# Two token lists, a slot plan and a first expert split made one stage earlier, in a decoder layer's expert stage

## The chip, the cores and the metric

One core of a Trainium2 chip runs the whole kernel in one launch. The metric is the device time of an execution in microseconds (us), the median of the runs; the profile is one further execution, and its positions are us from the start of its span. TensorE is called PE here, VectorE DVE, ScalarE ACT, GpSimd POOL, SyncE SP, as in the profile.

## The reference, cut to what matters

A decoder layer on 1792 tokens (16 sequences of 112) of width 512: self-attention, cross-attention, and a mixture of experts. Only the last part is touched:

```python
x = x + _L0_ffn_ref(_layernorm(x), ...)

def _L0_ffn_ref(hidden_states, classifier_w, e_score_correction_bias, gate_w, up_w, down_w):
    logits = einsum('bsh,eh->bse', x, classifier_w)      # 12 experts
    probs = softmax(logits)
    _, idx = top_k(probs + e_score_correction_bias, 2)   # two choices for each token
    rw = take_along_axis(probs, idx) * 1.5
    w_full = sum(one_hot(idx, 12) * rw[..., None])
    # experts 0 to 7 are real: silu(x gate) * (x up), times down (512 -> 256 -> 512)
    out = einsum('bse,bseh->bsh', w_full[..., :8], expert_out)
    # experts 8 to 11 return x itself
    out = out + x * sum(w_full[..., 8:], keepdims=True)
```

## The kernel before, in words

The layer is a row of stages, each a block with its own program for every engine; the engines meet at the end of a stage. Two stages matter.

**The output stage** (`cross_output`, named out in the profile) walks over 14 tiles of 128 tokens. For each tile PE multiplies by the output weights in three passes of split fp32 (48 products of 512 columns), DVE adds the residual, normalizes (with POOL for the root) and routes: `route` finds the two choices, `locate` (L1670 on) turns counts of earlier tokens into two places in a list, `dest_i`. POOL then writes the 128 token numbers into the list `tokens` in DRAM by two indirect DMAs, one for each choice (`scatter`, L1547 to L1553). Expert e's list is the region from 2048 e on; choices of experts 8 to 11 go to dump rows behind. Both choices write one list, under one semaphore, and each scatter waits until the one ahead of it has landed (L1551). A tile's scatters stand two to three tiles behind its products, so behind the last tile five are left: the second of tile 11, and both of tiles 12 and 13 (L1579 to L1582), then a wait for the last landing (L1583). The list is filled with zeros at the stage's start by a DMA of SP (L1507).

**The expert stage** (`experts`, named ffn) works on 21 slots of 256 list entries, each two units of 128 tokens, so 42 units. The plan (DVE, L2587 to L2603) turns the token counts `run` into tiles for each expert, and these into the expert of each slot (`who_i`) and its place in the list (`where_i`). SP loads the eight experts' weights one after the other, each load waiting for the landing of the one before (L2377 to L2380; 1.5 MB each). For each slot:

- ACT reads `where_i` and loads the slot's 256 list entries, 1 KB, from DRAM, two slots ahead (`load_list`, L2556 on);
- POOL (`prepare`, L2393 on) waits for them, copies them to `row_i`, and gathers the two units' rows of normalized tokens by two indirect DMAs; then it makes the low half of the slot's gate and up weights (L2411), while ACT makes the high halves (`split`, L2506) and DVE the low half of the down weights (L2609);
- PE's `step` i transposes unit i+1 (L2445), multiplies unit i by gate and up, transposes the activations of unit i-1 and multiplies unit i-2 by down. The transposes of unit i+1 stand ahead of the products of unit i in PE's order, so a late gather stops PE.

A slot's list load stands at the end of ACT's `step` of four units earlier, behind the copy of a finished unit (`copy_y`). At the start of the stage ACT waits for the plan (L2565), loads the lists of slots 0 and 1, then splits slot 0's weights and turns the first unit. At the end the 28 results are gathered, added and stored.

The functions that the diff touches follow.

Of the kernel before, what the change touches and what calls it, by code (L numbers as in the profile page):

```python
# [7 lines left out]
F32 = mybir.dt.float32  # L8
F32R = mybir.dt.float32r
# [10 lines left out]
P = 128  # L20
# [1384 lines left out]

def cross_output(nc, oT, ahead_of, res, router, keep):
# [4 lines left out]
    with ctx:  # L1411
# [30 lines left out]
        acc, oh, place, weight, run, rows_n, tokens = keep  # L1442
# [33 lines left out]
        scattered = ev('tokens_listed', 2, 0, 16)  # L1476
# [9 lines left out]
        def _(sp):  # L1486
# [20 lines left out]
            sp.dma_start(tokens.rearrange('(p n) o -> p (n o)', p=P), fill[:, :]).then_inc(list_ready, 16)  # L1507
# [12 lines left out]
        def _(pool):  # L1520
# [26 lines left out]
            def scatter(t, c, par):  # L1547
                if c == 0:
                    wait(pool, p_step, t, 4)
                if c or not isinstance(t, int) or t:  # L1550
                    wait(pool, scattered, t, c - 1)  # L1551
                carry(pool, t, ticks)
                pool.indirect_dma_start(tokens, bass.IndirectOffsetOnAxis(ap=dest_i[par][:, c:c + 1], axis=0), id_i[par][:, :], None).then_inc(scattered.sem, 16)  # L1553
# [15 lines left out]
            pool.wait_ge(list_ready, 16)  # L1569
# [13 lines left out]
            wait(pool, scattered, TT - 1, 1)  # L1583

        @block.scalar
        def _(act):
# [35 lines left out]
            route(TT - 1)  # L1622

        @block.vector
        def _(dve):
# [44 lines left out]
            def locate(t, par):  # L1670
# [5 lines left out]
                if not isinstance(t, int) or t > 1:  # L1676
                    wait(dve, scattered, t, -3)
# [28 lines left out]
            locate(TT - 1, 1)  # L1706

# [573 lines left out]
def experts(nc, weights, acc, oh, place, weight, run, rows_n, tokens, rows_y, out):  # L2281
# [14 lines left out]
    with ctx:  # L2296
# [4 lines left out]
        w_hi = [sb(f"w_hi{i}", [P, WW], F32R) for i in range(2)]  # L2301
        w_lo = [sb(f"w_lo{i}", [P, WW], F32R) for i in range(2)]
# [10 lines left out]
        slot_i = sb("slot_i", [P, NS + 1], I32)  # L2313
        slot = sb("slot", [P, NS + 1])
        tiles = sb("tiles", [P, E])
        begin = sb("begin", [P, E])
        behind = sb("behind", [P, E, NS + 1])
        past = sb("past", [P, E, NS + 1])
        who = sb("who", [P, NS + 1])
        skip = sb("skip", [P, NS + 1])  # L2320
        where = sb("where", [P, NS + 1])
        who_i = sb("who_i", [P, NS + 1], I32)
        where_i = sb("where_i", [P, NS + 1], I32)
        list_i = sb("list_i", [P, NS, 2], I32)
# [10 lines left out]
        planned = ctx.sem("slots_planned")  # L2335
        plan_step = ctx.sem("plan_step")
        w_in = ctx.sem("weights_loaded")
        list_in = ev("lists_loaded", 1, step=16)
# [49 lines left out]
        def _(pool):  # L2388
            pool.iota(slot_i[:, :], pattern=[[1, NS + 1]], base=0, channel_multiplier=0).then_inc(id_ready, 1)
            identity(pool, ident[:, :], id_ready, 1)  # L2390
            pool.wait_ge(planned, 1)

            def prepare(h, i):  # L2393
# [3 lines left out]
                e = pool.value_load(who_i[0:1, bass.ds(s, 1)], min_val=0, max_val=E - 1)  # L2397
                wait(pool, list_in, s)
# [6 lines left out]
                for half in range(2):  # L2405
                    pool.indirect_dma_start(xg[2 * b + half][:, :], None, rows_n,
                                            bass.IndirectOffsetOnAxis(ap=row_i[b][:, half:half + 1], axis=0))\
                        .then_inc(x_in[2 * b + half].sem, 16)
                wait(pool, g_hi, s)
# [4 lines left out]
            with pool.Fori(0, NS // 2) as h:  # L2414
                prepare(h, 0)
                prepare(h, 1)
# [15 lines left out]
        def _(pe):  # L2432
            pe.wait_ge(id_ready, 3)
# [58 lines left out]
        def _(act):  # L2492
# [4 lines left out]
            def split(h, i, part):  # L2497

                s, b = h * 2 + i, i % 2
                e = act.value_load(who_i[0:1, bass.ds(s, 1)], min_val=0, max_val=E - 1)  # L2500
# [55 lines left out]
            def load_list(h, i):  # L2556
# [17 lines left out]
        def _(dve):  # L2574
# [10 lines left out]
            ROUND = RopeTables.ROUND  # L2585

            dve.wait_ge(id_ready, 1)  # L2587
            dve.tensor_copy(slot[:, :], slot_i[:, :])
            dve.tensor_scalar(tiles[:, :], run[:, :], 1.0 / ST, (ST - 1) / (2.0 * ST), ALU.mult, ALU.add)
            then(dve.memset(begin[:, :], 0.0))  # L2590
            then(dve.tensor_scalar(tiles[:, :], tiles[:, :], ROUND, ROUND, ALU.add, ALU.subtract))
            for e in range(1, E):
                then(dve.tensor_tensor(begin[:, e:e + 1], begin[:, e - 1:e], tiles[:, e - 1:e], ALU.add))
            then(dve.tensor_tensor(behind[:, :, :], over_heads(slot[:, :], E), along(begin[:, :], NS + 1), ALU.is_ge))

            dve.tensor_tensor(past[:, 1:E, :], behind[:, 1:E, :], along(tiles[:, 0:E - 1], NS + 1), ALU.mult)
            then(dve.tensor_reduce(who[:, :], behind[:, 1:E, :].rearrange("p e s -> p s e"), AX.X, ALU.add))
            then(dve.tensor_reduce(skip[:, :], past[:, 1:E, :].rearrange("p e s -> p s e"), AX.X, ALU.add))
            then(dve.tensor_tensor(skip[:, :], slot[:, :], skip[:, :], ALU.subtract))
# [65 lines left out]
def build(nc, x, ctxT, pos_ctx, pos_x, pos_rows, inv_freq, q_proj, wq_rotT, wkvaT, kv_ln, kv_b, woT, xwqT, xwkT, xwvT,  # L2665
# [36 lines left out]
    with ExitStack() as ctx:  # L2702
# [7 lines left out]
        with cross_out_w:  # L2710
            cross_output(nc, o2T, cross_out_w, x1, (clsT, bias), keep)
# [54 lines left out]
```

## Time and profile before

| | us |
|---|---|
| median of 3 runs | 2459.24 (2457.08 to 2464.03) |
| the profiled execution: its own time | 2460.55 |
| its span | 2458.8 |
| PE busy in the span | 2173.5 (88%) |
| DVE, ACT, POOL busy | 1405.2, 977.7, 896.4 |
| output stage's first instruction | 1926.2 |
| expert stage's first instruction | 2167.3 |
| first product of the expert stage | 2183.1 |

The profile names an instruction by its line, its engine, and out<-in by the program's tensors, with buffer numbers left out. An engine with a q (POOLq, ACTq, SPq) is its instruction queue: issues of DMAs, waits, register work. A row of the timeline has start, duration, engine, line and operation, and in brackets how long the engine was idle before it and what ended that.

### The profile page before, as it was taken

The page shows a single profiled execution, that of the slowest core. Times are in us where ns is not written, and L with a number is a line of the kernel's source. Part 1 is how long each engine was busy: PE and PEld are TensorE (multiplying, and loading weights), DVE is VectorE, ACT ScalarE, POOL GpSimd, SP SyncE. Part 2 cuts the span into 40 slices and gives each one's busy share as a digit, 9 for nine tenths or more (in the row PEclk, how much of TensorE's full clock was granted, in tenths as well). Part 3 has the DMA queues.
Part 4 walks back from the last instruction along what each step waited for, and adds up shares of the span by engine and source line. Part 5 has one row for each costly group of instructions (what it writes and reads, how often), then busy time and mean ns, then how long its engine had stood idle before and what let it go on. Part 6 is the DMA issues. An engine that isn't in the chain of part 4 may idle for free. (4 is left out here: it accounts for less than half of the span.)

```text
span 2458.8 us, 35777 instructions
## 1 busy us (share of the span) xinstructions
PE 2173.5 (88%) x10448; PEld 1660.2 (68%) x10448; DVE 1405.2 (57%) x3086; ACT 977.7 (40%) x1960; POOL 896.4 (36%) x906
## 2 busy tenths in 40 slices
PE   5689999995799997799999999999998799749991
PEld 3678888883677775566666666666665578637771
DVE  3635555554888886365555555555555255535554
ACT  2313333334233322355555555555555222125660
POOL 2400000001666666334232232332334355346664
PEclk8899999997899998899999999999999899869996
DMA  8621212125345454242222222222211344264336
GB/s 288 171 73 38 65 34 67 34 79 174 111 135 152 137 153 156 75 124 59 79 59 64 61 58 66 58 60 80 59 51 34 108 105 105 51 208 129 104 105 196
DMA packets 293922, 244.00 MB, mean 99 GB/s; under 512 B 151906, under 2 KB 258898, under 8 KB 290386
## 3 DMA queue, kind: packets, MB, share of 16 engines
q1 hardware_dynamic: 273186, 190.42, 26.6%
q10 hardware_dynamic: 14160, 34.22, 3.8%
q0 software_dynamic: 6496, 18.37, 2.7%
q8 instruction: 41, 0.67, 0.1%
q14 instruction: 39, 0.32, 0.1%
HBM read 149.42 MB, written 93.53 MB: 99 GB/s over the span
## 5 line engine op out<-in xcount | busy, mean ns | idle before, releaser
L2239 DVE TENSOR_REDUCE ca_top<-ca_ps_s 112x1 f32<-112x487 f32 x256 | 168.8, 659 | 241.3 <-PE ca_ps_s L2051 241.3
L2140 ACT ACTIVATE ca_prob<-ca_ps_s,ca_down,ca_scales 112x487 f32<-112x487 f32 x256 | 194.0, 758 | 194.1 <-DVE ca_down L2243 194.1
L1975 POOL TENSOR_TENSOR ca_k<-ca_k 125x512 f32<-125x512 f32 x64 | 81.1, 1268 | 484.6 <-DVE ca_k L2224 484.6
L2051 PE MATMUL ca_ps_s<-ca_kT,ca_qT 128*112 128x487 f32 x512 | 231.9, 575 | 0.8 <-issue 0.8
L75 PE MATMUL out_ps_y<-out_w_hi,out_o_hi 128*128 128x512 f32 x448 | 187.6, 419 | 42.4 <-DVE out_o_lo L1208 16.5
L2067 PE MATMUL ca_ps_o<-ca_pT,ca_v 125*128 125x448 f32 (+1 forms) x512 | 204.9, 542 | 0.6 <-ACT ca_pT L2148 0.6
L75 PE MATMUL ca_ps_p<-ca_w_hi,ca_c_hi 128*125 128x512 f32 x384 | 174.5, 454 | 24.9 <-POOL ca_c_lo L1969 24.9
L77 PE MATMUL out_ps_y<-out_w_hi,out_o_lo 128*128 128x512 f32 x448 | 180.5, 403 | 0.0
L76 PE MATMUL out_ps_y<-out_w_lo,out_o_hi 128*128 128x512 f32 x448 | 180.4, 403 | 0.0
L599 POOL COPY sa_val<-lat_v 112x128 f32<-112x128 f32 (+1 forms) x64 | 18.9, 296 | 409.7 <-PE sa_ps_o L656 409.4
L2067 PEld LDWEIGHTS ca_ps_o<-ca_pT,ca_v 125*128 125x128 f32 (+1 forms) x512 | 97.7, 191 | 102.4 <-issue 101.6
L76 PE MATMUL ca_ps_p<-ca_w_lo,ca_c_hi 128*125 128x512 f32 x384 | 154.0, 401 | 0.0
L77 PE MATMUL ca_ps_p<-ca_w_hi,ca_c_lo 128*125 128x512 f32 x384 | 153.8, 401 | 0.0
L2058 PEld LDWEIGHTS ca_ps_t<-ca_ident,ca_prob 112*125 112x125 f32 x1024 | 131.8, 189 | 28.4 <-DVE ca_prob L2250 16.2
L2058 PE MATMUL ca_ps_t<-ca_ident,ca_prob 112*125 112x112 f32 x1024 | 133.6, 272 | 10.7 <-DVE ca_prob L2250 10.2
L75 PEld LDWEIGHTS out_ps_y<-out_w_hi,out_o_hi 128*128 128x128 f32 x448 | 87.3, 195 | 65.6 <-issue 27.9
L2250 DVE TENSOR_SCALAR ca_prob<-ca_prob,ca_inv 112x487 f32<-112x487 f32 x256 | 123.2, 481 | 9.0
L2148 ACT ACTIVATE ca_pT<-ca_ps_t 125x448 f32<-125x448 f32 x256 | 125.5, 543 | 5.7 <-PE ca_ps_t L2058 5.7
L75 PE MATMUL sa_ps_q<-sa_xh,qf_hi 128*128 128x448 f32 (+1 forms) x256 | 115.5, 451 | 8.3 <-DMA sa_xl<-x0T_lo 8.3
L2051 PEld LDWEIGHTS ca_ps_s<-ca_kT,ca_qT 128*112 128x112 f32 x512 | 80.9, 178 | 61.1 <-issue 61.1
L2221 DVE TENSOR_TENSOR ca_k<-ca_ps_p,ca_tab 125x512 f32<-125x512 f32 x64 | 44.3, 692 | 121.7 <-ACT ca_sq L2120 121.7
L707 ACT ACTIVATE sa_ov<-sa_ps_o 128x448 f32<-128x448 f32 x64 | 35.0, 547 | 196.6 <-PE sa_ps_o L656 187.8
(291 smaller groups left out, 5694.0 us busy)
## 6 DMA issues: line engine op xcount, KB each, us to landing
self_outT<-sa_ov SPq DMA_DIRECT2D x64, 224.0 KB, 2.4
out_o_raw<-self_outT SPq DMA_DIRECT2D x56, 256.0 KB, 2.9
cross_qT<-out_qt SPq DMA_DIRECT2D x56, 256.0 KB, 2.6
ca_qT<-cross_qT SPq DMA_DIRECT2D x64, 224.0 KB, 2.8
cross_outT<-ca_ov SPq DMA_DIRECT2D x64, 224.0 KB, 3.1
out_o_raw<-cross_outT SPq DMA_DIRECT2D x56, 256.0 KB, 3.8
ffn_raw<-in_expert_w SPq DMA_DIRECT2D x8, 1536.0 KB
ca_c_first<-in_ctxT SPq DMA_DIRECT2D x15, 750.0 KB, 5.1
```

Of the source, the lines that this page charges most:

```text
L75: pe.matmul(out, a_hi, b_hi, start=start, stop=False)
L76: pe.matmul(out, a_hi, b_lo, start=False, stop=False)
L77: return pe.matmul(out, a_lo, b_hi, start=False, stop=stop)
L1975: pool.tensor_tensor(k1[0:m, :], k1[0:m, :], k2[0:m, :], ALU.add).then_inc(k_added.sem, 1)
L2051: pe.matmul(ps_s[j % 2][:, :], qT[i % 2][:, j, :], kT[par][:, i, :], start=True, stop=True).then_inc(scored.sem, 1)
L2058: mm = pe.transpose(ps_t[j % 2][0:CT, t, :], prob[j][:, t * CT:(t + 1) * CT], ident[0:S, 0:S])
L2067: mm = pe.matmul(ps_o[:, :, :], v[par][0:M[t], t, i * HD:(i + 1) * HD], pT[i % 2][0:M[t], t, :, :], start=(t == 0), stop=(t == 3))
L2140: act.activation(prob[j][:, 0:KV], ps_s[j % 2][:, :], ACT.Exp, bias=down[:, j:j + 1], scale=scales[par][:, n:n + 1], accum_out=total[:, j: ...
L2148: act.activation(pT[i % 2][0:CT, :, j, :], ps_t[j % 2][0:CT, :, :], ACT.Copy).then_inc(pT_ready.sem, 1)
L2221: dve.tensor_tensor(h4(k1[0:m, :]), h4(ps), over_heads(tab[par][0:m, i, 0, :], HQ), ALU.mult)
L2239: dve.tensor_reduce(top[:, j:j + 1], ps_s[j % 2][:, :], AX.X, ALU.max, negate=True).then_inc(topped.sem, 1)
L2250: dve.tensor_scalar(prob[j][:, 0:KV], prob[j][:, 0:KV], inv[:, j:j + 1], None, ALU.mult).then_inc(probs.sem, 1)
```

## The change

It does three things.

1. There are two lists in DRAM, one for each choice, each with its own semaphore. A scatter waits only for the earlier scatter of its own choice. Both lists are filled with zeros at the start. In the expert stage ACT loads the slot's entries of both lists, and POOL adds the two, instead of copying one. Places are as before, so at each place at most one list has a token.
2. The plan (`SlotPlan`) is made by DVE at the end of the output stage, behind the last `locate`. Expert 0 gets at least one tile, so that slot 0 always belongs to expert 0. The expert stage no longer waits for the plan.
3. Expert 0's weights are loaded a first time early in the output stage (`FirstExpert`, SP, behind the fills). ACT makes their high half behind its last routing step, POOL the low half behind its last scatter. Slot 0 then does without its three splits; SP's eight loads in the expert stage stay.

POOL's `prepare` of slots 0 and 1 is written out ahead of its loop, and reads the slot's expert behind the gathers.

```diff
+class SlotPlan:
...
+    def make(self, dve):
...
+        then(dve.tensor_scalar(tiles[:, 0:1], tiles[:, 0:1], 1.0, None, ALU.max))
...
+class FirstExpert(ExitStack):
...
+    def load(self, eng):
+        eng.dma_start(self.raw[:, :], self.src).then_inc(self.loaded, 16)
+    def high(self, act):
+        act.wait_ge(self.loaded, 16)
+        act.activation(self.hi[:, :], self.raw[:, :], ACT.Copy).then_inc(self.hi_ready, 1)
+    def low(self, pool):
+        pool.wait_ge(self.hi_ready, 1)
+        pool.tensor_tensor(self.lo[:, :], self.raw[:, :], self.hi[:, :], ALU.subtract)
 def cross_output(nc, oT, ahead_of, res, router, keep):
...
-        scattered = ev('tokens_listed', 2, 0, 16)
+        scattered = [ev(f'tokens_listed{c}', 1, 0, 16) for c in range(2)]
+        plan = SlotPlan(ctx, run, slots)
...
-            sp.dma_start(tokens.rearrange('(p n) o -> p (n o)', p=P), fill[:, :]).then_inc(list_ready, 16)
+            for c in range(2):
+                sp.dma_start(tokens[c].rearrange('(p n) o -> p (n o)', p=P), fill[:, :]).then_inc(list_ready, 16)
+            first_w.load(sp)
...
-                if c or not isinstance(t, int) or t:
-                    wait(pool, scattered, t, c - 1)
+                if not isinstance(t, int) or t:
+                    wait(pool, scattered[c], t, -1)
...
             for t in range(TT - 2, TT):
                 for c in range(2):
                     scatter(t, c, t % 2)
-            wait(pool, scattered, TT - 1, 1)
+            first_w.low(pool)
+            for c in range(2):
+                wait(pool, scattered[c], TT - 1)
...
             route(TT - 1)
+            first_w.high(act)
...
             locate(TT - 1, 1)
+            plan.make(dve)
...
 def experts(...)
-            pool.wait_ge(planned, 1)
...
-                pool.tensor_copy(row_i[b][:, :], list_i[:, bass.ds(s, 1), :].rearrange("p o h -> p (o h)"))\
+                pool.tensor_tensor(row_i[b][:, :], *(l[:, bass.ds(s, 1), :].rearrange("p o h -> p (o h)").bitcast(U32) for l in list_i), ALU.add)\
...
-            with pool.Fori(0, NS // 2) as h:
+            prepare(0, 0)
+            prepare(0, 1)
+            with pool.Fori(1, NS // 2) as h:
...
+                if isinstance(s, int) and s == 0:
+                    act.sem_inc((g_hi, d_hi)[part].sem, 1)
+                    return
...
-                act.dma_start(list_i[:, bass.ds(s, 1), :].rearrange("p o h -> p (o h)"),
-                              tokens[bass.ds(at, ST), :].rearrange("(p h) o -> p (h o)", h=2)).then_inc(list_in.sem, 16)
+                for c in range(2):
+                    act.dma_start(list_i[c][:, bass.ds(s, 1), :].rearrange("p o h -> p (o h)"),
+                                  tokens[c][bass.ds(at, ST), :].rearrange("(p h) o -> p (h o)", h=2)).then_inc(list_in.sem, 16)
-            act.wait_ge(planned, 1)
```

How the instructions stand at two places. POOL at the seam of the two stages, before (the seven DMAs are the last scatters of the output stage):

```order
L1553 DMA tokens_of_experts<-out_id_i,out_dest_i 19840x1 x7
L1411 UNCONDITIONAL_BRANCH
L2387 UNCONDITIONAL_BRANCH
L2389 IOTA ffn_slot_i 128x22
L131 MEMSET ffn_ident 128x128
L133 AFFINE_SELECT ffn_ident<-ffn_ident 128x128
```

and with the change:

```order
L1631 DMA tokens_of_experts<-out_id_i,out_dest_i 19840x1 x7
L1478 TENSOR_TENSOR first_lo<-first_raw,first_hi 128x3072
L1486 UNCONDITIONAL_BRANCH
L2460 UNCONDITIONAL_BRANCH
L131 MEMSET ffn_ident 128x128
L133 AFFINE_SELECT ffn_ident<-ffn_ident 128x128
L2471 TENSOR_TENSOR ffn_row_i<-ffn_list_i 128x2
L2476 DMA ffn_xg<-x_normed,ffn_row_i 128x512 x2
```

The subtraction of 3072 columns stands between the last scatter and the end of the stage, and the first gathers stand with no subtraction between them.

ACT in its loop over the units, around the list of a slot, before (the loads `ffn_list_i` are the list's):

```order
L2559 TENSOR_LOAD ffn_where_i
L2559 ISA x2
L63 REGISTER_ALU
L2562 ISA
L2562 DMA ffn_list_i<-tokens_of_experts 128x2
L63 REGISTER_ALU
L2513 ACTIVATE ffn_xh<-ffn_ps_x 128x512
```

and with the change:

```order
L2642 ISA
L2642 DMA ffn_list_i<-tokens_of_experts 128x2
L2642 REGISTER_ALU
L2642 DMA ffn_list_i<-tokens_of_experts 128x2
L63 REGISTER_ALU
L2592 ACTIVATE ffn_xh<-ffn_ps_x 128x512
```

One more DMA issue, and a register step ahead of it, stand between a slot's list and the next conversion.

## Rows read from the trace of the kernel before

**Rows 1.** Timeline of all engines at the output stage's end: start, us, engine, operation.

```profile
2148.83 0.96 POOL L1553 DMA_INDIRECT tokens_of_experts<-out_id_i,out_dest_i  x1 [3.60 <-DVE out_dest_i L1684]
...
2150.75 0.17 DVE L1684 CAST out_dest_i<-out_dest 128x2 uint32<-128x2 f32 x1
2154.50 0.96 POOL L1553 DMA_INDIRECT tokens_of_experts<-out_id_i,out_dest_i  x1 [4.71 <-DMA tokens_of_experts<-out_id_i,out_dest_i]
...
2161.99 0.96 POOL L1553 DMA_INDIRECT tokens_of_experts<-out_id_i,out_dest_i  x1 [1.95 <-DMA tokens_of_experts<-out_id_i,out_dest_i]
...
2167.34 0.15 POOL L2389 IOTA ffn_slot_i<- 128x22 int32 x1 [4.40 <-POOLq L1411]
```

**Rows 2.** DMA issues: scatters at 2148.83 and 2161.99 (last: us to landing); all list transfers.

```profile
tokens_of_experts<-out_id_i,out_dest_i POOLq DMA_INDIRECT x1, 5.4
...
tokens_of_experts<-out_id_i,out_dest_i POOLq DMA_INDIRECT x1, 2.6
...
DMA to landing us min/median/max: 1.7/3.7/8.9
```

**Rows 3.** POOL's subtractions (group: busy us, mean ns), and the output stage's first tiles.

```profile
L2411 POOL TENSOR_TENSOR ffn_w_lo<-ffn_raw,ffn_w_hi 128x2048 fp32r<-128x2048 f32 x21 | 96.5, 4597 | 16.9 <-ACT ffn_w_hi L2506 16.0 <-issue 0.5
...
1938.85 1.29 POOL L1524 TENSOR_TENSOR out_o_lo<-out_o_raw,out_o_hi 128x512 fp32r<-128x512 f32 x1 [0.48 <-ACT out_o_hi L1591]
...
1946.61 0.69 DVE L1634 TENSOR_TENSOR out_y<-out_ps_y,out_r_in 128x512 f32<-128x512 f32 x1 [8.45 <-PE out_ps_y L77]
```

**Rows 4.** Timeline of the expert stage's start, from the plan's last step.

```profile
2171.81 0.17 DVE L2603 CAST ffn_where_i<-ffn_where 128x22 int32<-128x22 f32 x1
2172.94 2.25 ACTq L2562 DMA_DIRECT2D ffn_list_i<-tokens_of_experts  x2
...
2176.10 1.01 POOL L2406 DMA_INDIRECT ffn_xg<-x_normed,ffn_row_i  x1 [0.90 <-POOL ffn_row_i L2401]
...
2183.10 0.77 PE L75 MATMUL ffn_ps_g<-ffn_w_hi,ffn_xh 128*128 128x512 f32 x1 [0.47 <-POOL ffn_w_lo L2411]
```

**Rows 5.** SP's last seven loads as one row; the second of them (timeline of SP).

```profile
2173.67 42.34 SPq L2380 DMA_DIRECT2D ffn_raw<-in_expert_w  x7
...
2179.82 0.33 SPq L2380 DMA_DIRECT2D ffn_raw<-in_expert_w  x1
```

**Rows 6.** DMA packets and issues from 2174.9 to 2178.6, last row 2178.6 to 2179.6.

```profile
q1 hardware_dynamic: 104, 1.28, 87.3%
...
ffn_xg<-x_normed,ffn_row_i POOLq DMA_INDIRECT x2, 4.2
ffn_list_i<-tokens_of_experts ACTq DMA_DIRECT2D x1, 1.0 KB, 5.2
...
q10 hardware_dynamic: 144, 0.00, 8.1%
```

**Rows 7.** Chain of waits: two list loads, beside a weight load and without one.

```profile
2216.27 6.16 DMA ffn_list_i<-tokens_of_experts
...
2241.43 1.77 DMA ffn_list_i<-tokens_of_experts
```

**Rows 8.** PE's first transposes of slots 4, 13, 14, 10; sum of waits, 2240 to 2400.

```profile
2227.63 1.11 PE L2445 MATMUL ffn_ps_x<-ffn_ident,ffn_xg 128*128 128x128 f32 x4 [4.16 <-DMA ffn_xg<-x_normed,ffn_row_i]
...
2318.97 0.66 PE L2445 MATMUL ffn_ps_x<-ffn_ident,ffn_xg 128*128 128x128 f32 x4 [1.57 <-DMA ffn_xg<-x_normed,ffn_row_i]
...
2328.66 0.60 PE L2445 MATMUL ffn_ps_x<-ffn_ident,ffn_xg 128*128 128x128 f32 x4
...
2288.14 0.66 PE L2445 MATMUL ffn_ps_x<-ffn_ident,ffn_xg 128*128 128x128 f32 x4
...
PE ffn_ps_x L2445 <- DMA ffn_xg<-x_normed,ffn_row_i: 4.3, 6, 1.6
```

**Rows 9.** SP issues DMAs back to back in the output stage: first and last of four.

```profile
1929.20 0.54 SPq L1496 DMA_DIRECT2D out_r_in<-x  x1
...
1930.73 0.43 SPq L1507 DMA_DIRECT2D tokens_of_experts<-out_fill  x1
```

More of the change, by code:

```diff
@@ new lines, with __init__ @@
+class FirstExpert(ExitStack):
+    def __init__(self, nc, src, ctx):
+        super().__init__()
+        W = src.shape[2]
+        self.src = src[0]
+        self.hi, self.lo = (ctx.enter_context(nc.sbuf_tensor(f"first_{n}", [P, W], F32R)) for n in ("hi", "lo"))
+        self.raw = self.enter_context(nc.sbuf_tensor("first_raw", [P, W], F32, side="right"))
+        self.loaded = nc.alloc_semaphore(name="first_expert_loaded")
+        self.hi_ready = nc.alloc_semaphore(name="first_expert_hi")
+    def load(self, eng):
[6 more added lines that the diff above has]
+        pool.tensor_tensor(self.lo[:, :], self.raw[:, :], self.hi[:, :], ALU.subtract)
@@ L1441, in cross_output @@
         cls_src, bias_src = router
-        acc, oh, place, weight, run, rows_n, tokens = keep
+        acc, oh, place, weight, run, rows_n, tokens, slots, first_w = keep
         cls = sb('cls', [P, KD, TOTAL])
@@ L1567, in body @@
                     low(t + 2, 3)
-            pool.wait_ge(list_ready, 16)
+            pool.wait_ge(list_ready, 32)
+            plan.number(pool)
             for c in range(NQ):
@@ L2278, in cross_attention, with experts @@
     return ctx
-def experts(nc, weights, acc, oh, place, weight, run, rows_n, tokens, rows_y, out):
+def experts(nc, weights, acc, oh, place, weight, run, rows_n, tokens, slots, first_w, rows_y, out):
     KI = INTER // P
@@ L2300, in experts @@
         raw = sb("raw", [P, E, WW])
-        w_hi = [sb(f"w_hi{i}", [P, WW], F32R) for i in range(2)]
-        w_lo = [sb(f"w_lo{i}", [P, WW], F32R) for i in range(2)]
+        w_hi = [first_w.hi, sb("w_hi1", [P, WW], F32R)]
+        w_lo = [first_w.lo, sb("w_lo1", [P, WW], F32R)]
+        begin, who_i, where_i = slots
         gu_of = lambda w: w[:, 0:GW].rearrange("p (k i) -> p k i", k=KD)
@@ L2312, in experts @@
         yt = [sb(f"yt{i}", [P, D]) for i in range(2)]
[L2313 to L2324, printed above, removed]
+        list_i = [sb(f"list_i{c}", [P, NS, 2], I32) for c in range(2)]
         row_i = [sb(f"row_i{i}", [P, 2], U32) for i in range(2)]
@@ L2499, in split @@
                 s, b = h * 2 + i, i % 2
+                if isinstance(s, int) and s == 0:
+                    act.sem_inc((g_hi, d_hi)[part].sem, 1)
+                    return
                 e = act.value_load(who_i[0:1, bass.ds(s, 1)], min_val=0, max_val=E - 1)
@@ L2583, in then @@
                 dve.wait_ge(plan_step, count[0])
[L2585 to L2599, printed above, removed]
-            then(dve.tensor_scalar(where[:, :], who[:, :], float(REGION), None, ALU.mult))
-            then(dve.scalar_tensor_tensor(where[:, :], skip[:, :], float(ST), where[:, :], ALU.mult, ALU.add))
-            dve.tensor_copy(who_i[:, :], who[:, :])
-            dve.tensor_copy(where_i[:, :], where[:, :]).then_inc(planned, 1)
             def low_d(h, i):
                 s, b = h * 2 + i, i % 2
+                if isinstance(s, int) and s == 0:
+                    dve.sem_inc(d_lo.sem, 1)
+                    return
                 e = dve.value_load(who_i[0:1, bass.ds(s, 1)], min_val=0, max_val=E - 1)
@@ L2675, in build @@
     rows_n, rows_y = dram("x2_normed", (T, D)), dram("expert_rows", (NS * ST, D))
-    tokens = nc.dram_tensor("tokens_of_experts", (DUMP + P, 1), I32).ap()
+    tokens = [nc.dram_tensor(f"tokens_of_experts{c}", (DUMP + P, 1), I32).ap() for c in range(2)]
     x_rows = x.rearrange("b s d -> (b s) d")
@@ L2708, in build @@
         run = sb("tokens_of_expert", [P, E])
-        keep = acc, oh, place, weight, run, rows_n, tokens
-        with cross_out_w:
+        slots = sb("slot_begin", [P, E]), sb("slot_expert", [P, NS + 1], I32), sb("slot_list", [P, NS + 1], I32)
+        first_w = FirstExpert(nc, expert_w, ctx)
+        keep = acc, oh, place, weight, run, rows_n, tokens, slots, first_w
+        with cross_out_w, first_w:
             cross_output(nc, o2T, cross_out_w, x1, (clsT, bias), keep)
```

57 lines of the change are left out of this document (48 added, 9 removed).

## The prediction

> **What bounds the kernel now.** I read the timeline at the end of the output stage first, then the start of the expert stage, then DMA traffic there, then the loop's waits. PE is busy 88% of the span, so a change beside PE is worth only what it takes from PE's waits. The profiled execution took 2460.55, 1.31 above the median 2459.24; I sum against it and take 1.31 off at the end. About 0.3% (7.4 us) is what a measurement here can tell from no change.
>
> In the tail of the output stage the reader sees scatters one after the other [rows 1]: the first of tile 12 starts at 2148.83 and lands 5.4 later, at 2154.23 [rows 2]; the next starts 0.27 after that, and the last at 2161.99 lands at 2164.59. The expert stage's first instruction starts at 2167.34 (called T0 below), 2.75 behind that landing.
>
> At the start of the expert stage the plan ends at 2171.98, the list of slot 0 is issued 0.96 later, and PE's first product starts at 2183.10, 15.8 after T0 [rows 4]. Seven of the eight weight loads are issued from 2173.67 on; the second of these at 2179.82, when the one before has landed, and the last ends its issue at 2216.01 [rows 5]. Small transfers wait for the rest of a load: from 2174.9 to 2178.6 only the loads' queue moves packets, and the list issued in that stretch's beginning takes 5.2; its queue's packets appear afterwards [rows 6]. Later the same 1 KB list takes 6.16 beside the last load and 1.77 without one [rows 7]. This makes slot 4 late: PE stands 4.16 at 2227.63 for its rows [rows 8]. So the first 60 us of the stage follow the loads, not the plan.
>
> **The change, part by part.**
>
> *Scatters in two chains.* The first of tile 12 still starts at 2148.83. Its second need not wait for it: 0.96 of issue and 0.27 later, 2150.06. The first of tile 13 waits for the landing at 2154.23 and starts at 2154.50, as the next scatter does now; its second 1.23 later, 2155.73. POOL is free at 2156.7 instead of 2162.95, and 6.2 is gained there.
>
> *Slot 0's low half on POOL.* It comes behind that: 3072 columns. POOL's 2048 columns take 4.597, 512 take 1.29 [rows 3]; 1.10 for each 512 between them, so 4.597 + 2 x 1.10 = 6.80, until 2163.5. The last landings are over by then (2155.73 + 5.4 = 2161.1). With 0.3 to meet, T0 comes at about 2163.8: **3.5 earlier**. The bounds: had tile 12's scatter landed in 2.6 like the last one, 6.3 earlier; in 8.9, the longest of all the kernel's list transfers [rows 2], nothing; and if the 2.75 that now lie between the last landing and T0 follow POOL's end too, 1.0. ACT's high half needs only the routing before 2150.75 [rows 1] and has six us until POOL comes to it: nothing. Were that cover gone, POOL's start would be put off by what ACT is late.
>
> *The plan on DVE.* It takes about as long as now, from T0 2167.34 to 2171.98, at most 4.6; behind the last step at 2150.75 [rows 1] it ends by 2155.6, under POOL's work: nothing.
>
> *Fills and an early load on SP.* One issue more (0.51, from four issues in 1.53 [rows 9]) and a 1.5 MB load, about 6.2 by its siblings [rows 5], stand ahead of the second tile's weights. POOL splits that tile from 1938.85, and DVE finishes the first tile, for which it waits 8.45 on PE, at 1946.6 [rows 3]. A delay of up to 6.2 lies under the first tile: nothing; without that cover, up to 6.2 slower.
>
> *Lists of slots 0 and 1 without the plan.* They are issued about 1.1 after T0 (0.96 behind the plan [rows 4] and a little) instead of 5.6. But the first load starts at T0 as now and is through 6.3 later (2167.34 to 2173.67). By rows 6 the list then lands behind it, about 6.5 after T0, the gather falls into the second load, and its rows come when that load ends, 12.5 after T0, as now. So the first product stays about 15.8 after T0: **nothing**. Slot 0's three splits are gone, but the first product waited only 0.47 for the last of them [rows 4], and slot 4's 4.16 take up anything less than themselves; what is late next is the gather. Bounds: nothing, and rival A.
>
> *The second list.* One more DMA, serial on ACT's queue, in every slot, and an addition in place of a copy. By rows 9 it stands 0.51 behind the first; with the addition I take 0.55. It pays where PE waits for a gather. Slot 4: 0.55. From slot 6 on there is next to no slack: between 2240 and 2400 PE waits six times, 4.3 in all, at most 1.6; slot 10 has no margin; and a wait gives the next slot its slack (slot 13 waits 1.57, slot 14 not) [rows 8]. So about every second slot pays: six, and slot 10, 7 x 0.55 = 3.85. Bounds: nothing if it lands with the first, and 16 x 0.55 = 8.8 if every slot pays. ACT's extra issue itself stands ahead of a conversion that PE needs a step later: nothing beyond this.
>
> **The sum**: -3.5 + 0 + 0.55 + 3.85 = +0.9, so 2461.45 in the profiled execution, **2460.1** as a median. Own range, by the bounds: 2459.24 - 6.3 + 0.55 = 2453.5 to 2459.24 - 1.0 + 8.8 = 2467.0; with both ends not met together, 2455 to 2464.
>
> **The rivals.**
>
> A, *the loads don't hold the stage*. If the first list gets through beside the load it takes 1.77 and a second one 0.51: it lands 3.4 after T0, the gather is issued some 1.0 behind that (0.90 behind POOL's copy [rows 4]), at 4.4 instead of 8.8 (2176.10), and all comes 4.4 earlier. Or the lock slips only once: slot 4's list is issued at 2216.27, hardly 0.6 behind the last load's issue (which ended at 2216.01, after 0.33); a shift of 0.6 would let it land in 1.8 instead of 6.16, and the 4.16 of slot 4 are gone. Either is worth 4.2 to 4.4: 2460.1 - 4.4 = 2455.7; with C also, 2451.3. Against: rows 6 and 7. For: the margin of 0.6 is thin, and 0.20 is what I give it. The Trainium skill, DMA: Bandwidth & Descriptors (Queues, rings and completion order), says that each DMA engine takes turns between the queues that have work, one packet at a time; by that rule the list would be let in after one packet, and A would hold. The trace does not agree: 104 packets of the loads went by in 3.7 us [rows 6] before a packet of the list's queue did.
>
> C, *the second list is hidden*: it lands with the first or in the gather's slack. Then only -3.5 stays: 2455.7. For: lists without a load beside them take 1.77 [rows 7], most of it not issue. Against: the six waits of [rows 8] leave no slack. Chance 0.12.
>
> B, *the second list is served behind the first*, with a whole 1.77 of its own [rows 7]. Then eight slots pay 1.77: 14.2 - 3.5 = +10.7, **2469.9**. It decides from (7.4 + 3.5) / 8 = 1.36 a list on. Against: ACT issues both without a wait between them, and SP's issues follow each other at 0.51 [rows 9]. Chance 0.08. On this the Trainium skill, DMA: Bandwidth & Descriptors (Two DMAs through the same engine are not ordered), says that descriptors of a queue start in order but overlap, which speaks against B; no row of this kernel shows two lists at once.
>
> Or *the change doesn't do what it says*: the stage's end keeps its 2.75 behind POOL, and only 1.0 is gained: 2459.24 - 1.0 + 4.4 = 2462.6. It lies in my own range.
>
> **How the numbers follow.** Forecast 0.60, A 0.20, C 0.12, B 0.08. The forecast and C lie within 0.3% (2451.9 to 2466.6) whole but for an end; A too, unless C joins it or both of its ways do, for which I give 0.11 to faster; slower is B and a 0.01 of the forecast's upper end, 0.09; the same is 0.80. The range takes in A and C (2455.7 each), comes near A with C (2451.3), and the forecast's upper bounds, not B: 2452 to 2466.
>
> **What would show it.** Right: T0 is 3 to 4 earlier, behind a POOL subtraction of about 6.8; the first lists are issued 1.1 after T0 but land at 6.5 or later; the first product stands 15.8 after T0 again; slot 4 still waits over 4; the two lists of a slot are issued about 0.5 apart, and PE's waits for gathered rows in the loop grow from 4.3 to about 8. Wrong: a first list that lands within 4 of T0, or a slot 4 without a wait (A); waits in the loop unchanged (C) or above 14 (B); a T0 that is not earlier; PE's second tile in the output stage waiting for its weights.

## The result, and the profile after

The changed kernel takes 2449.09 us (median of 6 runs, 2445.85 to 2451.18) where the kernel before, run beside it, takes 2458.48 (2455.27 to 2468.51). The ratio is 0.9953, 95% interval 0.9934 to 0.9973: faster by 0.3 to 0.7%. The forecast of no change, 2460.1 with a range of 2452 to 2466, was wrong. So was its sign: the sum stood at +0.9.

The profiled execution took 2447.70 (span 2446.0), against 2460.55 (span 2458.8). The difference of spans, 12.8, falls into stretches that meet at four points: PE's first and last product of the output stage, T0 (the expert stage's first instruction), and PE's first transpose of slot 20.

| stretch | before | after | gain |
|---|---|---|---|
| start to the output stage's first product | 1932.87 | 1931.73 | 1.1 |
| to its last product (14 tiles) | 2130.26 | 2118.01 | 11.1 |
| to T0 | 2167.34 | 2154.41 | 0.7 |
| to slot 20's first transpose | 2389.15 | 2375.75 | 0.5 |
| to the end of the span | 2458.8 | 2446.0 | -0.6 |

Nearly all of it was made where the prediction had not looked: in the tiles of the output stage, ahead of the tail. The next view is a table of stretches, of the kernel before: length, busy time (and count) of PE, its weight loads, DVE, ACT and POOL, the granted clock of TensorE, DMA share, GB/s. The first row holds tiles 1 to 13, the others tiles 6, 7 and 12.

```profile
1946.20:2130.30 184.10, 179.97 (x868) 148.34 (x867) 105.32 (x334) 41.35 (x86) 95.40 (x96) 0.96 0.41 102
2016.10:2029.60 13.50, 13.50 (x57) 10.91 (x57) 7.84 (x26) 2.81 (x7) 6.95 (x7) 0.88 0.42 117
2029.60:2043.00 13.40, 13.36 (x67) 10.77 (x66) 8.88 (x26) 3.21 (x8) 7.96 (x8) 1.00 0.42 109
2102.20:2116.90 14.70, 14.70 (x57) 11.80 (x57) 7.09 (x25) 2.81 (x7) 8.26 (x9) 0.80 0.33 71
```

The same view of the changed kernel, tiles 1 to 13:

```profile
1945.70:2118.00 172.30, 172.30 (x868) 143.57 (x866) 97.17 (x334) 41.77 (x86) 97.25 (x97) 1.00 0.43 111
```

The same 868 records of PE take 184.1 before and 172.3 after. Before, PE idles 184.10 - 179.97 = 4.1 and is busy 179.97 - 172.30 = 7.7 longer, at a granted clock of 0.96 as a mean, 0.88 in tile 6 and 0.80 in tile 12, which both follow a wait of PE; in tile 7 the clock is 1.00 again. After, PE never waits there and the clock stays at 1.00.

These means hide three stretches of the kernel before in which the clock stands at 0.50, the level of 1.2 GHz. The rows begin 1.8, 3.2 and 1.3 behind the ends of PE's three waits in these tiles (2014.23, 2043.55 and 2099.97):

```profile
2016.00:2019.30 3.30, 3.30 (x10) 2.62 (x10) 0.18 (x1) 0.00 (x0) 3.18 (x5) 0.50 0.05 13
2046.70:2050.00 3.30, 3.30 (x10) 2.54 (x9) 0.68 (x3) 0.52 (x3) 2.00 (x4) 0.50 0.53 56
2101.30:2108.00 6.70, 6.70 (x20) 5.44 (x20) 2.37 (x12) 0.61 (x3) 5.05 (x6) 0.50 0.44 57
```

In tile 0, products start 0.43 apart at that level (1933.43, 1933.86) and 0.23 apart at 1.00 (1938.28, 1938.51). So the 13.3 of these rows lose about 6, an estimate, of the 7.7.

What makes PE wait shows in the timeline of the kernel before around tile 5 (rows as in [rows 1]; L277 is the end of POOL's root of a tile's variance, L269 DVE's normalization, L1663 a step of DVE's routing, L1748 PE's count of the choices).

```profile
1999.84 0.98 POOL L1553 DMA_INDIRECT tokens_of_experts<-out_id_i,out_dest_i  x1 [4.88 <-DMA tokens_of_experts<-out_id_i,out_dest_i]
2000.85 2.55 POOL L1524 TENSOR_TENSOR out_o_lo<-out_o_raw,out_o_hi 128x512 fp32r<-128x512 f32 x2
2003.67 0.57 POOL L277 TENSOR_TENSOR out_mean_var<-out_mean_var,out_minus_half 128x1 f32<-128x1 f32 x1
2004.28 0.55 DVE L269 TENSOR_SCALAR out_yn<-out_y,out_mean_var 128x512 f32<-128x512 f32 x1 [4.29 <-POOL out_mean_var L277]
2006.98 1.10 POOL L1553 DMA_INDIRECT tokens_of_experts<-out_id_i,out_dest_i  x1 [2.73 <-DMA tokens_of_experts<-out_id_i,out_dest_i]
2007.40 3.28 DVE L1663 TENSOR_TENSOR out_chosen<-out_hot 128x12 f32<-128x12 f32 x1
2008.11 2.53 POOL L1524 TENSOR_TENSOR out_o_lo<-out_o_raw,out_o_hi 128x512 fp32r<-128x512 f32 x2
2014.01 0.17 DVE L1684 CAST out_dest_i<-out_dest 128x2 uint32<-128x2 f32 x1
2014.23 0.39 PE L1748 MATMUL out_ps_c<-out_chosen,out_below 128*128 128x8 f32 x2 [2.75 <-DVE out_dest_i L1684]
```

Read it downwards. POOL stands at a scatter for 4.88 until the scatter ahead of it has landed. Two subtractions and the tile's root are queued behind it. DVE waits 4.29 for the root, so its routing is late. A second delay comes on top. The next scatter also waits for a landing (2.73), and the two subtractions behind it fall into DVE's routing: DVE's addition at 2007.40 takes 3.28, where 12 of its 14 take 0.17, and ends at 2010.67, as the subtractions do (2008.11 + 2.53). PE needs the routing for its count, which stands in its queue ahead of the next tile's products, and waits 2.75.

By these rows either delay alone would have stayed under PE's products: without the addition's 3.1, or with a root 3.0 earlier (in the changed kernel DVE waits at most 1.3 for one), DVE is done before PE's 2.75 begin. PE's other two waits, 0.59 and 0.80, have the same ahead of them: a second scatter that starts 0.8 behind a landing, and two DVE instructions that end with a subtraction (1.75 and 1.22 ahead of 2043.55, 1.97 and 1.32 ahead of 2099.97; undisturbed they take about 0.2). No run takes the two delays apart.

The waits of the two kernels in these tiles, sums with times and longest, first before (POOL, POOL, DVE, PE), then after (POOL, DVE):

```profile
POOL tokens_of_experts L1553 <- DVE out_dest_i L1684: 24.0, 7, 6.2
POOL tokens_of_experts L1553 <- DMA tokens_of_experts<-out_id_i,out_dest_i: 13.0, 5, 4.9
DVE out_yn L269 <- POOL out_mean_var L277: 27.5, 13, 4.3
PE out_ps_c L1748 <- DVE out_dest_i L1684: 4.1, 3, 2.7
```

```profile
POOL tokens_of_experts L1631 <- DVE out_dest_i L1767: 8.0, 3, 6.2
DVE out_yn L269 <- POOL out_mean_var L277: 15.2, 13, 1.3
```

The 13.0 are too low: the view puts four more waits of second scatters, 8.6 in all, down to ACT, and each of these ends 0.8 behind the landing of the first. With two chains POOL's wait for landings is gone here, DVE's wait for the root never exceeds 1.3, and no DVE instruction beside a subtraction takes over 1.26 (DVE's 334 instructions are busy for 97.2 instead of 105.3, in the tables above). The scatters have not become faster: the 28 of the stage land in 5.4 at the median before and 5.6 after. In the changed kernel the second scatters of tiles 2 to 9 start 4.6 to 4.8 behind the first, in tiles 2 to 7 by 0.2 to 1.0 sooner than the first lands; in tile 0 they are 5.2 apart, and the first takes 7.9 to land. One chain turns such a difference into a wait in POOL's queue.

The tail, and the first instruction of the expert stage, in the timeline of POOL after (against [rows 1]):

```profile
2136.59 0.96 POOL L1631 DMA_INDIRECT tokens_of_experts<-out_id_i,out_dest_i  x1 [6.51 <-DVE out_dest_i L1767]
2137.86 0.96 POOL L1631 DMA_INDIRECT tokens_of_experts<-out_id_i,out_dest_i  x1 [0.30 <-issue]
2142.89 0.96 POOL L1631 DMA_INDIRECT tokens_of_experts<-out_id_i,out_dest_i  x1 [4.07 <-DMA tokens_of_experts<-out_id_i,out_dest_i]
...
2145.14 6.66 POOL L1478 TENSOR_TENSOR first_lo<-first_raw,first_hi 128x3072 fp32r<-128x3072 f32 x1
2154.41 0.20 POOL L131 MEMSET ffn_ident<- 128x128 f32 x1 [2.61 <-POOLq L1486]
```

The chains run as forecast, and the subtraction takes 6.66 (forecast 6.80). But 2.61 lie between its end and T0, where the sum had 0.3. From the last product the stage now needs 36.4 to T0, 37.1 before.

The expert stage's start after (against [rows 4]): the four loads of two slots' lists, POOL's addition, the first gather, PE's first product.

```profile
2155.54 6.76 ACTq L2642 DMA_DIRECT2D ffn_list_i<-tokens_of_experts  x4
2161.38 0.20 POOL L2471 TENSOR_TENSOR ffn_row_i<-ffn_list_i 128x2 uint32<-128x2 uint32 x1 [6.32 <-DMA ffn_list_i<-tokens_of_experts]
2161.86 1.03 POOL L2476 DMA_INDIRECT ffn_xg<-x_normed,ffn_row_i  x1 [0.29 <-POOL ffn_row_i L2471]
...
2170.76 0.77 PE L75 MATMUL ffn_ps_g<-first_hi,ffn_xh 128*128 128x512 f32 x1 [0.61 <-issue]
```

The first list is issued 1.1 behind T0 and used 7.0 behind it; the first product stands 16.35 behind T0, where it stood 15.76. In the loop, PE's waits for gathered rows from slot 5 to slot 20 are 4.7 against [rows 8]'s 4.3, but the stretch between these slots' first transposes takes 151.7 against 150.3 (next section).

### The profile page after: what moved, and what is told of

Same layout as the page of the kernel before. It is cut to its first block and busy times, and to the rows that moved or that the text cites. A ratio compares the mean times of both kernels' runs of the same rounds, so it can differ in the third digit from the quotient of the medians.

```text
span 2446.0 us, 35833 instructions
## 1 busy us (share of the span) xinstructions
PE 2165.9 (89%) x10448; PEld 1653.9 (68%) x10448; DVE 1396.6 (57%) x3086; ACT 977.5 (40%) x1959; POOL 898.7 (37%) x906
## 5 line engine op out<-in xcount | busy, mean ns | idle before, releaser
L2142 PEld LDWEIGHTS ca_ps_t<-ca_ident,ca_prob 112*125 112x125 f32 x1024 | 131.8, 189 | 28.4 <-DVE ca_prob L2334 15.8
```

The lines of the kernel that those rows point to most:

```text
L2142: mm = pe.transpose(ps_t[j % 2][0:CT, t, :], prob[j][:, t * CT:(t + 1) * CT], ident[0:S, 0:S])
```

## The experiments

Theory 1: the gain is made in the tiles by the two chains of scatters; plan and early weights bring nothing. Its rival: plan and early weights make it. Each kernel was timed against the kernel before on the same chip; the chips differ between groups of runs, so kernels of different groups compare best by their ratios. Three points of each profile are given beside the ratio: what PE needs from the output stage's first to its last product, from that to T0, and from T0 to the first product of the expert stage.

| kernel | median | ratio, 95% interval | 14 tiles | tail | start |
|---|---|---|---|---|---|
| before | 2458.48 | | 197.4 | 37.1 | 15.8 |
| the change | 2449.09 | 0.9953 (0.9934 to 0.9973) | 186.3 | 36.4 | 16.4 |
| e1_lists_only | 2446.23 | 0.9955 (0.9941 to 0.9969) | 186.8 | 32.6 | 16.6 |
| e2_one_chain | 2464.11 | 1.0021 (1.0010 to 1.0032) | 196.1 | 42.1 | 16.3 |
| e3_no_first | 2445.35 | 0.9956 (0.9937 to 0.9975) | 186.3 | 32.9 | 16.3 |
| e5_loads_late | 2449.24 | 0.9971 (0.9956 to 0.9986) | 186.3 | 36.1 | 10.1 |
| e6_three_lists | 2449.89 | 0.9975 (0.9963 to 0.9988) | 185.8 | 36.4 | 16.3 |
| e8_half_loads | 2441.36 | 0.9936 (0.9917 to 0.9956) | 186.3 | 32.2 | 13.8 |
| e9_ahead3 | 2434.26 | 0.9902 (0.9881 to 0.9923) | 186.0 | 32.6 | 22.8 |
| e10_both | 2429.95 | 0.9890 (0.9869 to 0.9911) | 185.8 | 32.3 | 17.6 |
| e11_before_both | 2447.44 | 0.9960 (0.9945 to 0.9976) | 192.8 | 37.9 | 22.1 |
| e12_first_early | 2429.26 | 0.9884 (0.9867 to 0.9901) | 186.3 | 37.5 | 12.9 |
| e13_no_plan | 2435.55 | 0.9917 (0.9900 to 0.9935) | 186.9 | 32.3 | 22.7 |
| e10_again | 2429.44 | 0.9895 (0.9877 to 0.9913) | 185.9 | 32.3 | 17.6 |

**e1_lists_only**: the kernel before, with the hunks of part 1 alone.

```diff
-        scattered = ev('tokens_listed', 2, 0, 16)
+        scattered = [ev(f'tokens_listed{c}', 1, 0, 16) for c in range(2)]
...
-                if c or not isinstance(t, int) or t:
-                    wait(pool, scattered, t, c - 1)
+                if not isinstance(t, int) or t:
+                    wait(pool, scattered[c], t, -1)
```

> The kernel before with part 1 of the change alone: two lists, two semaphores, both lists loaded and added; plan and slot 0's weights as before. Theory 1 (the gain is made in the output stage's tiles: a scatter that waits in POOL's queue makes POOL's root, then DVE, then PE late, and two chains end that): PE's 14 tiles in the output stage are 13.4 apart as with the change, the last tile's products end about 2118 instead of 2130, the expert stage starts 12 to 15 earlier than before, and the median is 2446 to 2450. Rival (the plan and the early weights make the gain, the tiles' shift in the profile is chance): PE's tiles still show gaps of 2 to 5 us, and the median is 2457 to 2460.

Theory 1 holds: part 1 alone gives the whole gain, 0.9955 against the change's 0.9953. The tiles close up to 186.8, and the tail, without the subtraction, is 4.5 shorter than before. T0 lies at 2151.20, 16.1 ahead of before.

**e2_one_chain**: the changed kernel with nothing but the wait put back.

```diff
-                if not isinstance(t, int) or t:
-                    wait(pool, scattered[c], t, -1)
+                if c or not isinstance(t, int) or t:
+                    wait(pool, scattered[1 - c], t, c - 1)
```

> The changed kernel with one thing undone: each scatter again waits for the landing of the scatter ahead of it, whichever list that wrote. Lists, plan and early weights stay as changed. Theory 1: the gaps between PE's tiles return, and with POOL's subtraction behind the last scatter the tail is longer than before by about 6: median 2458 to 2465. Rival (plan and early weights make the gain): median 2448 to 2452.

2464.11, slower than before by 0.1 to 0.3%. The gaps are back: its table of stretches for tiles 1 to 13 has PE idle 4.0 and a mean clock of 0.97, and POOL waits for landings again.

```profile
1944.50:2127.60 183.10, 179.07 (x872) 147.79 (x870) 106.42 (x334) 41.24 (x86) 96.93 (x98) 0.97 0.42 105
```

```profile
POOL tokens_of_experts L1631 <- DMA tokens_of_experts<-out_id_i,out_dest_i: 11.8, 5, 4.1
```

One wait, with all else as in the change, is worth the tiles' 9.8 and 5.7 of the tail. The rival theory is out.

**e3_no_first**: the change without its part 3.

```diff
-            first_w.load(sp)
...
-            first_w.low(pool)
...
-            first_w.high(act)
```

> The changed kernel without part 3: no early load of expert 0, slot 0 is split in the expert stage again. Theory 1: POOL's 6.7 at the output stage's end go, the last landing sets the end, so the expert stage starts about 2 to 2.5 earlier; the first product stands 15 to 16 after it, slots 2 and 4 are set by the weight loads as before: median 2446 to 2449, at most 3 faster than the change. Rival (slot 0's early split is worth its 6.7 on the path to the first product): the first product comes 3 to 6 later than with the change, median 2452 to 2455.

The tail is 3.5 shorter, the first product's distance from T0 stays (16.3), and the median is 2445.35. The intervals of the ratios (0.9937 to 0.9975, and 0.9934 to 0.9973) do not tell it from the change; the profile shows only that the early split costs 3.5 at the stage's end and gives nothing at the start.

**e5_loads_late**: the change, with SP's loads held until slot 0's rows have landed.

```diff
+            for half in range(2):
+                sp.wait_ge(x_in[half].sem, 16)
             sp.dma_start(raw[:, 0, :], weights[0]).then_inc(w_in, 16)
```

> The changed kernel, but SP's first weight load of the expert stage waits until slot 0's gathered rows have landed. If lists and gathers are held behind the weight loads (the step of the prediction on the stage's start): lists land 2 to 3 after issue instead of 5.8, the first product comes about 9 to 10 after the stage's start instead of 15, slot 2's rows about 5 earlier, slots 4 and 5 may be held by the later loads: median 2443 to 2448. Rival (not held, the 6 us are the transfers' own): the first product stays at 15 and every expert's weights come 9 later: median 2449 to 2458.

The mechanism is as the prediction had it, the expected gain did not come: 2449.24 lies where the rival was put, but the rival's mechanism, a first product that stays at 15, does not show. POOL's rows of this kernel:

```profile
2155.40 0.20 POOL L131 MEMSET ffn_ident<- 128x128 f32 x1 [2.61 <-POOLq L1486]
...
2158.83 0.19 POOL L2473 TENSOR_TENSOR ffn_row_i<-ffn_list_i 128x2 uint32<-128x2 uint32 x1 [2.79 <-DMA ffn_list_i<-tokens_of_experts]
2159.31 1.02 POOL L2478 DMA_INDIRECT ffn_xg<-x_normed,ffn_row_i  x1 [0.29 <-POOL ffn_row_i L2473]
```

Without a load in flight the lists are there 3.4 behind T0 instead of 7.0, and the first product 10.1 behind it instead of 16.4. Then ACT stands at slot 1's split until the late load has landed, and the conversion of unit 1 is queued behind it; PE waits 5.8 for that in one piece. ACT's row and PE's:

```profile
2172.42 1.91 ACT L2587 ACTIVATE ffn_w_hi<-ffn_raw 128x2048 fp32r x1 [7.80 <-DMA ffn_raw<-in_expert_w]
```

```profile
2175.67 0.80 PE L75 MATMUL ffn_ps_g<-first_hi,ffn_xh 128*128 128x512 f32 x1 [5.81 <-DVE ffn_xl L2678]
```

The 6 are given back.

**e6_three_lists**: the change with one more list load in every slot.

```diff
+                act.dma_start(spare[:, bass.ds(s, 1), :].rearrange("p o h -> p (o h)"),
+                              tokens[0][bass.ds(at, ST), :].rearrange("(p h) o -> p (h o)", h=2)).then_inc(list_in.sem, 16)
```

> The changed kernel with a third list load in every slot (the first list once more, into a spare tensor; POOL waits for it too). The step of the prediction (0.55 on the path in every second slot from slot 6 on): PE's waits for gathered rows from slot 5 to slot 20 grow by about 4 to 8 to 9 to 13, median 2453 to 2454. Theory that the loop absorbs a late list (waits of 4.3 before, 4.7 with the change): the waits stay at 5 to 6, median 2449 to 2451.

PE's waits for gathered rows between slots 5 and 20 (sum, times, longest), after and with three lists:

```profile
PE ffn_ps_x L2521 <- DMA ffn_xg<-x_normed,ffn_row_i: 4.7, 10, 1.0
```

```profile
PE ffn_ps_x L2522 <- DMA ffn_xg<-x_normed,ffn_row_i: 4.2, 10, 0.9
```

One list 4.3, two lists 4.7 (3.7 in e2, 4.9 in e1, 5.0 in e3), three lists 4.2: as idle time of PE these waits do not grow. The stretch itself does. From slot 5's first transpose to slot 20's it takes 150.3 with one list, 151.7 with two (150.9 to 151.8 in e1, e2, e3 and e5) and 153.0 with three. So one more list costs about 1.3 over these 15 slots, most of which the profile does not count as idle. The step that priced it at 3.85 had the size wrong, and the theory that the loop absorbs it does not hold in full; the medians cannot tell e6 from the change. Why the idle time stays is not settled. A gather issued later landed sooner in a part of e6's slots (3.3 to 3.7 in slots 6 to 13, where the change has 3.8 to 4.9); from slot 14 on, where gathers land about alike, PE's waits are 3.2 in e6 and 1.6 in the change. No run takes that apart.

**e8_half_loads** (on e3): each expert's weights in two loads.

```diff
-            sp.dma_start(raw[:, 0, :], weights[0]).then_inc(w_in, 16)
-            for e in range(1, E):
-                sp.wait_ge(w_in, 16 * e)
-                sp.dma_start(raw[:, e, :], weights[e]).then_inc(w_in, 16)
+            for n in range(2 * E):
+                if n:
+                    sp.wait_ge(w_in, 16 * n)
+                cols = (slice(0, GW), slice(GW, WW))[n % 2]
+                sp.dma_start(raw[:, n // 2, cols], weights[n // 2][:, cols]).then_inc(w_in, 16)
...
-                act.wait_ge(w_in, e * 16 + 16)
+                act.wait_ge(w_in, e * 32 + 16 * part + 16)
```

> The kernel of e3_no_first (no early weights) with each expert's weight load in two: 1 MB gate and up, then 0.5 MB down, each waiting for the landing of the one before. If a small transfer is held until the load in flight ends, the first lists land about 5 after the stage's start instead of 6.8, the first gather at 9 to 10, the first product at 11 to 13 instead of 15.9, and the waits of slots 2 to 4 shrink: median 2440 to 2445. Rival (the gap between two loads is what counts, and twice as many gaps only stretch the loads): 2445 to 2450.

2441.36: held transfers are held for less, and the first product stands 13.8 behind T0.

**e9_ahead3** (on e3): lists three slots ahead. **e10_both**: this and the halves.

```diff
-    AHEAD = 2
+    AHEAD = 3
...
-        list_i = [sb(f"list_i{c}", [P, NS, 2], I32) for c in range(2)]
+        list_i = [sb(f"list_i{c}", [P, NS + 1, 2], I32) for c in range(2)]
```

> The kernel of e3_no_first with lists loaded three slots ahead instead of two (22 lists instead of 21). If the list's landing is on the path to a gather in the loop, PE's waits from slot 5 on (5.0) fall below 1, and slots 2 to 4 wait less: median 2438 to 2443. If the gather alone sets it (POOL gathers as soon as a buffer is free): waits as before, 2445 to 2447.

> Both of the last two edits together on e3_no_first: loads in halves and lists three slots ahead. If both hold: 2435 to 2441. If neither: 2445 to 2450.

e9 has no wait of PE for rows from slot 5 on, and takes 144.6 from slot 5 to slot 20: the lists' landing was on the path all the time. With one list it was too (e11 below: one wait of 0.3, 145.1). The start of e9 is longer (22.8), as ACT now issues slot 2's list, behind two held ones, ahead of slot 0's split. With the halves that shrinks to 17.6, and e10_both, in which the two gains add up (4.0 and 11.1 against e3, 15.4 together), takes 2429.95, and 2429.44 when run again: faster than the change by 19 as medians on different chips, by 14 to 15 as ratios. From T0 to slot 20 its PE waits for rows twice, of which the first is 22.9 (it reaches back into the output stage), and 5.6 for slot 0's low half.

```profile
PE ffn_ps_x L2516 <- DMA ffn_xg<-x_normed,ffn_row_i: 23.1, 2, 22.9
PE ffn_ps_g L75 <- POOL first_lo L2480: 5.6, 1, 5.6
```

**e11_before_both**: the same two edits on the kernel before. **e12_first_early**: e10_both with part 3, its halves moved ahead of the last scatters. **e13_no_plan**: the two edits on e1, so e10_both without part 2.

```diff
             scatter(TT - 3, 1, 1)
+            first_w.low(pool)
             for t in range(TT - 2, TT):
```

> The kernel before (one list, one chain of scatters) with the two edits of e10_both alone: weight loads in halves, lists three slots ahead. The edits touch only the expert stage, the chain of scatters only the output stage. Theory 1: the gaps between PE's tiles stay, so the run is slower than e10_both by what the change made in the tiles and the tail, 10 to 14: median 2440 to 2444. Rival (the two lists cost the loop what the sum put at 3.85, and one list gives that back): 2436 to 2439.

> The kernel of e10_both with part 3 of the change put back, but ACT's and POOL's halves of slot 0's weights moved ahead of the last two tiles' scatters, where POOL waits 6 for DVE. If the early split is worth its 4.6 once loads no longer hold the first gather and no subtraction stands behind the last scatter: the expert stage starts as in e10_both, the first product stands 2 to 4 earlier after it, median 2425 to 2429. Rival (slot 1, which still needs the loads, takes it back): 2429 to 2432.

> The kernel of e1_lists_only (two lists, plan made in the expert stage) with loads in halves and lists three slots ahead, so e10_both without part 2, the early plan. If the early plan was worth nothing only because the first lists waited behind a 1.5 MB load, it is worth its 4 to 5 here: first list issued 5.6 after the stage's start, first product 4 to 5 later after it, median 2433 to 2436. Rival (the start is set by the loads of slot 0's weights, whose halves come 17.6 after the stage's start in e10_both): 2429 to 2432.

> The same kernel as e10_both once more, on the same chip and beside the same runs of the kernel before as e13_no_plan: 2426 to 2433.

e11 takes 2447.44, 17.5 more than e10_both, more than expected: 7.0 in the tiles, 5.6 in the tail, 4.4 at the start. That one list would give the loop 3.85 back is refuted. The 4.4 are the plan, and e13 shows it alone: 6.1 slower than e10_again, 22.7 instead of 17.6 from T0 to the first product. So the early plan is worth little in the change (the times of e1 and e3 are alike; slot 5's first transpose stands 71.8 behind T0 in e1, 70.8 in e3), and 4 to 6 once the loads are in halves and the lists three slots ahead.

e12 equals e10_both in time: its start is 4.7 shorter, but its tail is 5.2 longer. POOL's subtraction now runs while DVE routes the last tile. It is over 4.2 before the first scatter of tile 12 can start; what the scatter waits for is DVE, of which one instruction stood until the subtraction ended. Three rows of e12, then the same DVE instruction in e10_again:

```profile
2131.32 6.67 POOL L1478 TENSOR_TENSOR first_lo<-first_raw,first_hi 128x3072 fp32r<-128x3072 f32 x1
2133.40 4.63 DVE L1736 TENSOR_SCALAR out_prob<-out_prob,out_small 128x12 f32<-128x12 f32 x1
2142.20 0.98 POOL L1631 DMA_INDIRECT tokens_of_experts<-out_id_i,out_dest_i  x1 [4.22 <-DVE out_dest_i L1768]
```

```profile
2133.54 0.23 DVE L1732 TENSOR_SCALAR out_prob<-out_prob,out_small 128x12 f32<-128x12 f32 x1
```

These 4.4 are most of the 5.2.

Not tried: one list with two chains. Both choices' scatters write the same rows behind the list, and without a wait between them nothing orders those writes.

## Why the prediction was wrong

**The step that failed** is "Scatters in two chains". It counted what the chain costs behind the last tile (6.2 on POOL) and took the 14 tiles ahead of it as untouched. [rows 1] show one pair of scatters; the same wait stands in every tile, and POOL stood at it in tiles 0 to 7, with subtractions and the root behind it, and DVE and PE behind these. The view of waits over tiles 1 to 13 shows it: 13.0 of POOL for landings, 27.5 of DVE for the root, 4.1 of PE, with a clock of 0.50 for 13.3 behind PE's waits. It does not show that DVE's routing is held by the late subtractions as well; the lengths of DVE's instructions do. This is worth 11.1 in the profiled executions, and 5.9 to 11.6 between the three profiles with one chain (192.8, 196.1, 197.4) and the eleven with two (185.8 to 186.9).

**The tail**: 0.7 earlier, not 3.5. The subtraction's length was right. The "0.3 to meet" was wrong: 2.61 lie between POOL's end and T0. [rows 1] had them as 2.75, and the prediction used them as a bound only, 1.0 earlier; that bound was close to the value. Two chains alone shorten the tail by 4.5 (e1), the early split takes 3.5 to 3.8 back (e3, e1).

**Plan, fills and early load**: nothing in the output stage, as forecast, and for the reason given: DVE's plan ends at 2143.5 and ACT's high half at 2134.5, both under POOL's work to 2151.8, and e1, which has neither plan nor early load there, is as fast.

**The start of the expert stage**: right up to the first product. The list goes out 1.1 behind T0 and is held; the first product stands 16.35 behind T0, forecast 15.8; e5 shows the holding by taking the load away. The list takes 5.8 beside a load (2155.54 to 2161.38) and 2.3 without (e5, list at 2156.53). Rival A is out in its first way. On it the Trainium skill, DMA: Bandwidth & Descriptors (Queues, rings and completion order), lets a queue in after one packet of the other. In the changed kernel 105 of the load's 128 pieces of 12 KB, which the profile counts as packets, moved from 2155.0 to 2159.0, and none of the list's; whether an engine's eight pieces of a load are one packet in the Trainium skill's sense no run shows. "Slot 4 still waits over 4" missed in its place: slot 3 waits 4.1 and slot 2 2.5, slot 4 not at all, and its first transpose stands 60.0 behind T0 (60.3 before).

**The second list**: the spacing was right (0.45 to 0.56), the price was not: 3.85 forecast for slots 6 to 20, about 1.3 measured from slot 5 to slot 20 (151.7 against 150.3), of which idle time of PE shows 0.4 (4.7 against 4.3). Rival C, nothing, was nearer. Rival B is out.

Put together, the terms as gains measured in the profiled executions are 11.1 (not in the sum), 0.7 (for 3.5) and about -1.3 for the lists (for -4.4). Slot 5's first transpose stands 69.7 behind T0, 71.5 before, a gain of 1.8 that the sum did not have: PE's waits for rows at slots 2 to 4 are 6.6 in all, where they were 8.4, a part of rival A's second way. The 1.1 at the front of the span belongs to no part of the change, and the -0.6 at its end is not explained. That the medians differ by 9.4 and the profiled executions by 12.8 is within the spread of the kernel before.

## What to carry to other kernels

A wait for a DMA in an in-order queue is priced over the whole loop that holds it, not at the seam where it is seen: compare the distance of two such instructions in the queue (4.6 here) with the landing time (5.4), and follow what stands behind the waiting one to the engine that bounds the stage, looking also at instructions that merely got longer. Work that is moved ahead is worth little while something else holds the path, and may be worth its full price once that is gone: the same plan brought nothing that the times show here, and 4 to 6 with smaller loads and earlier lists. When waits in a loop look evenly small, move the load that feeds them one step earlier before pricing its parts: that gave 11 us, as much as the whole change.

## What the runs showed of the hardware

A short wait of PE can cost more than itself. In the kernel before, 4.1 us of waits in tiles 1 to 13 came with 7.7 us of longer products. Behind each of the three waits (2.75, 0.59 and 0.80) the granted clock went to 0.50, for 3.3, 3.3 and 6.7 us. Not every wait does this: those of 0.74 in e2 and 0.94 in e11 were not followed by a fall. In the eleven profiles with two chains PE does not wait in these tiles, and the clock stays at 1.00.

A DVE instruction of a few columns can stand for as long as a subtraction of POOL runs. DVE's addition of 128x12 took 3.28 at 2007.40 (the row is shown above), 1.22 at 2038.78, and 0.17 in the other 12 of its 14. It ended as POOL's two subtractions of 512 columns did (2008.11 to 2010.64). In the tiles of the kernel before 17 DVE instructions took over 0.9, and 15 of them ended 0.02 to 0.05 behind a subtraction of POOL. e12 shows it by moving a subtraction: beside it an instruction took 4.63 that takes 0.23 in e10_again, and it ended 0.04 behind the subtraction. The Trainium skill, SBUF — State Buffer (SBUF: two separate sides), says that a DVE operation in a 2-port mode, or with two inputs from SBUF, and POOL share a port pair that one of them holds for a whole instruction while the other stands; these rows agree with that, and in which mode a DVE instruction ran no run shows.
